# Queries and keys projected from the split layer-norm rows of the embedding, with 1/std applied behind the product

**Profiler page.** One profiled execution on the slowest core, in us unless ns is written; L12 is line 12 of the kernel. 1 busy time (PEld: TensorE's weight loads), 2 busy tenths in 40 slices (PEclk: granted clock), 3 DMA queues, 4 the chain that ended last, 5 costly groups with the idle time before them and its releaser, 6 DMA issues.

```text
span 1216.0 us, 21451 instructions
## 1 busy us (share of the span) xinstructions
PE 1114.4 (92%) x6372; PEld 658.9 (54%) x6372; DVE 856.9 (70%) x1984; ACT 722.6 (59%) x991; POOL 429.2 (35%) x455
## 2 busy tenths in 40 slices
PE   1987479999999999999999999999998779999998
PEld 0875324344444444444444444544433469999998
DVE  4877578787777877877778778777773275555662
ACT  0663214666766766676667667666667555555552
POOL 7763460230212202202123022121201177777773
PEclk9999667999999999999999999999999989999999
DMA  6226381224133152251342424413302212222211
GB/s 191 79 61 207 97 174 55 91 80 131 62 97 121 63 130 93 80 139 52 104 115 67 130 84 85 133 50 106 106 27 85 77 45 86 89 81 78 78 52 40
DMA packets 95424, 113.12 MB, mean 93 GB/s; under 512 B 14289, under 2 KB 82608, under 8 KB 95376
## 3 DMA queue, kind: packets, MB, share of 16 engines
q1 hardware_dynamic: 91408, 103.08, 29.8%
q0 software_dynamic: 3968, 9.44, 2.8%
HBM read 66.07 MB, written 44.04 MB: 91 GB/s over the span
## 4 chain that ended last, share of the span: by engine, by line
PE 74%; DVE 10%; POOL 6%; issue 5%; ACT 4%; DMA 1%; ACTq 0%; SPq 0%; DVEq 0%
PE ps L1117 15%; PE ps L1086 12%; PE ps L1104 9%; PE ps L1429 8%; PE ps L1439 6%; DVE mx L963 5%; PE ps L1070 5%; POOL tok L301 5%; PE ps L1138 4%; PE ps L1050 3%; PE ps L1441 3%; PE ps L1125 2%; ACT wide L867 1%; PE ps L639 1%; PE ps L1061 1%
## 5 line engine op out<-in xcount | busy, mean ns | idle before, releaser
L963 DVE TENSOR_REDUCE mx<-ps 128x1 f32<-128x512 f32 x768 | 503.0, 687 | 146.5 <-PE ps L1086 141.9
L867 ACT ACTIVATE wide<-ps 128x1024 f32<-128x1024 f32 x384 | 381.4, 1022 | 57.1 <-PE ps L1104 55.6
L1117 PE MATMUL ps<-wide,kaug 128*32 128x512 f32 x1536 | 184.7, 598 | 1.1 <-ACT wide L867 1.1
L1086 PE MATMUL ps<-k_even,q_even 96*128 96x512 bf16 x384 | 144.4, 402 | 5.6 <-DVE mx L963 4.4
L1086 PE MATMUL ps<-wide 96*128 96x512 bf16 x384 | 137.5, 383 | 4.6 <-DVE mx L963 2.6
L767 POOL TENSOR_TENSOR rstd<-ve,half 128x2 f32<-128x2 f32 x32 | 23.8, 745 | 323.9 <-DVE ve L943 323.9
L775 POOL TENSOR_TENSOR rest<-x,part 128x512 f32<-128x512 f32 x48 | 55.6, 1158 | 229.7 <-ACT part L842 229.7
L1359 ACT ACTIVATE wide<-ps,b 128x512 f32<-128x512 f32 x96 | 66.8, 696 | 99.1 <-PE ps L1429 99.1
L1328 POOL TENSOR_TENSOR act_lo<-wide,act_hi 128x512 fp32r<-128x512 f32 x96 | 121.8, 1301 | 4.2 <-ACT act_hi L1362 4.2
L1429 PE MATMUL ps<-zc,w0c 128*128 128x512 f32 x480 | 120.7, 404 | 2.2 <-DVE zc L653 2.2
L1104 PE MATMUL ps<-wide 98*128 98x512 bf16 x384 | 113.8, 379 | 3.1 <-ACT wide L867 3.1
(11 more groups left out here) (149 smaller groups left out, 1608.8 us busy)
## 6 DMA issues: line engine op xcount, KB each, us to landing
parts_d<-part SPq DMA_DIRECT2D x48, 384.0 KB, 2.6
wide<-parts_d SPq DMA_DIRECT2D x288, 64.0 KB, 2.6
q_even<-parts_d SPq DMA_DIRECT2D x144, 64.0 KB, 2.9
k_even<-parts_d SPq DMA_DIRECT2D x144, 64.0 KB, 3.0
h_d<-h SPq DMA_DIRECT2D x16, 384.0 KB, 2.8
y_d<-z_or_y SPq DMA_DIRECT2D x16, 384.0 KB, 2.7
lnxb<-lnx_d SPq DMA_DIRECT2D x15, 383.2 KB, 4.1
lnx_d<-wide POOLq DMA_DIRECT2D x8, 384.0 KB, 11.3
```

The costliest lines, as they stand in the source:

```text
L867: act.activation(E[:, u % 2, s % 4, :, :], ps[:, 2 * (s % 2):2 * (s % 2) + 2, :], ACT.Exp, scale=SCALE).then_inc(a_exp, 1)
L963: dve.tensor_reduce(mx[:, k % NT, k // NT:k // NT + 1], ps[:, 4 + k % 2, :], AX_X, ALU.max, negate=True).then_inc(v_mx, 1)
L1086: pe.matmul(ps[:, 4 + k % 2, :], qs[par][0:ST, h, t * P:(t + 1) * P], ks[par][0:ST, h, :], start=True, stop=True).then_inc(t_mx, 1)
L1117: last = pe.matmul(ps[32 * j:32 * j + 32, 6, :], kaug[par][:, t, 4 * (u // 2) + j, :], E[:, u % 2, j, i, :], start=(t == 0), stop=(t == NT ...
```

**Starting point.**

| stretch, us | TensorE busy (instructions) | VectorE | ScalarE | GpSimd | granted clock |
|---|---|---|---|---|---|
| whole span | 1114.4 (6372) | 856.9 | 722.6 | 429.2 | 0.97 |
| 120 to 150 | 12.87 (49) | 17.57 | 6.69 | 15.21 | 0.67 |
| 150 to 180 | 21.46 (55) | 23.21 | 4.78 | 18.66 | 0.67 |
| 300 to 800 | 492.19 (2890) | 390.23 | 346.58 | 101.86 | 1.00 |
| 900 to 950 | 46.06 (289) | 20.91 | 37.35 | 4.53 | 1.00 |
| 950 to 1216 | 249.37 (1439) | 146.83 | 134.90 | 174.62 | 0.98 |

**Reference program.**

```python
def reference(...):
    # embedding block: all batches share one trace, so it needs a pass over all tokens first
    tok = wte[input_ids]
    Q = ln(tok) @ W_proj.T;  V = tok @ W_val.T                  # 8 heads of 64
    trace = 0.99 * trace0 + 0.1 * einsum('bhip,bhiq->hpq', Q[:, :, :-2], V[:, :, 2:]) / denom
    V_ret = einsum('bhsp,hpq->bhsq', shift_by_one(Q), trace)
    h = V_ret_flat @ W_out.T                                    # = shifted ln(tok) @ M, M from W_proj, trace, W_out
    # attention
    z = (h - mean(h)) / sqrt(var(h) + eps)
    q, k = z @ w_q, z @ w_k
    w = softmax(q @ k.T * 192 ** -0.5);  h = h + (w @ k) @ w_out
    # network: W0 = w_fc * C0, W1 = w_proj * C1, nine masks mixed by alpha_e, alpha_r into C0, C1
    h = h + gelu(layernorm(h) @ W0.T + b0) @ W1.T + b1
```

**Change tried.** q and k are no longer projected from normalised rows. The centred weight (w_qk less its column means) is multiplied by M once (`token_fold`), so that lnx times the folded weight gives q and k up to the factor 1/std of each token. lnx is split into a high and a low fp32r part (`lnx_high`, `lnx_low`), which feed both h0 (now five fp32r products for a tile, in place of one in float32) and the projection. 1/std goes to memory and comes back as a row broadcast over the partitions (`store_rstd`, `load_rstd`); VectorE multiplies it in as it takes the projection out of PSUM (`scale`). The normalised rows, their eight transposes for a batch and the copies behind them are gone. The warm-up has an order of its own; the mixing of the last five masks and the products with the network's weights move to the last batch.

```diff
+MIX_AT = (0, 1, 2, 3, 4)
+HIGH_AT = (13, 14)
-NORM_AT = (5, 6)
...
+            def token_fold(pe):
+                pe.wait_ge(c_m, 8)
+                pe.wait_ge(v_wp, 6)
+                for i in range(2):
+                    for c in range(2):
+                        last = pe.matmul(N_ps[:, i, :], MT[:, c, i * P:(i + 1) * P], wqk_s[:, c, :],
+                                         start=(c == 0), stop=(c == 1))
+                last.then_inc(t_m, 1)
...
             def load_x(n):
-                wait_apart(sp, t_h0, 2 * n, passed)
-                sp.dma_start(lnxb[:, :, 1:S], lnx_d[bass.ds(n, 1), :, :, 0:S - 1].rearrange("o p c t -> (o p) c t")
-                             ).then_inc(d_x, 16)
+                wait_apart(sp, l_ll, 2 * n, passed)
+                rows = lnx_d[bass.ds(n, 1), :, 0:S - 1].rearrange("o d t -> (o d) t")
+                sp.dma_start(lnxf[:, 0, 1:S], rows[0:P, :]).then_inc(d_x, 16)
+                for half_at in (0, P // 2):
+                    sp.dma_start(lnxf[half_at:half_at + P // 2, 1, 1:S], rows[P:D, :]).then_inc(d_x, 16)
+
+            def store_rstd(n):
+                wait_apart(sp, p_r2, 2 * n + 2, passed)
+                sp.dma_start(rstd_d.rearrange("o (t p) -> p (o t)", p=P), rstd2[:, :],
+                             allow_slow_non_contiguous=True).then_inc(d_rs, 16)
+
+            def load_rstd(n):
+                wait_apart(sp, v_x, 3 * n, passed)
+                wait_apart(sp, d_rs, 16 * n + 16, passed)
+                sp.dma_start(rstd_b[:, :], rstd_d.to_broadcast([P, S])).then_inc(d_rb, 16)
...
                     store_h0(b + 2)
                 if ahead:
                     load_x(b + 3)
+                if front:
+                    store_rstd(b + 2)
+                    load_rstd(b + 2)
                 load_max(b, par, 1)
...
             load_sums(sp, 0, 0)
+            sp.wait_ge(p_w0, 2)
             sp.wait_ge(p_w0c, 1)
...
             def h0_tiles(n, i, t, bank=7):
-                for c in range(2):
-                    last = pe.matmul(ps[:, bank, t * D:(t + 1) * D],
-                                     lnxb[:, c, (2 * i + t) * P:(2 * i + t + 1) * P], M[:, c, :],
-                                     start=(c == 0), stop=(c == 1))
+                for j, (w, l_part) in enumerate(USES):
+                    last = pe.matmul(ps[:, bank, t * D:(t + 1) * D], lx[:, l_part, (2 * i + t) * P:(2 * i + t + 1) * P],
+                                     M_c[:, w, :], start=(j == 0), stop=(j == len(USES) - 1))
...
-            def z_transpose(n, c, bank=7):
-                width = (P, D - P)[c]
-                if c == 0:
-                    pe.wait_ge(v_z, NT * n + NT)
-                for t in range(NT):
-                    last = pe.transpose(ps[0:width, bank, t * P:(t + 1) * P], z[:, t, c * P:c * P + width], ident[:, :])
-                last.then_inc(t_zt, 1)
...
-                    last = pe.matmul(ps[:, bank, :], wqk_c[:, w, c * P:(c + 1) * P], zc0[:, z_part, :],
+                    last = pe.matmul(ps[:, bank, :], wqk_c[:, w, c * P:(c + 1) * P], lx[:, l_part, :],
...
+            def lnx_low(n):
+                pool.wait_ge(a_lh, 2 * n + 1)
+                pool.tensor_tensor(lx[:, 2, :], lnxf[:, 0, :], lx[:, 0, :].bitcast(F32), ALU.subtract).then_inc(l_ll, 1)
+                wait_apart(pool, l_ll, 2 * n + 1, passed)
+                pool.wait_ge(a_lh, 2 * n + 2)
+                pool.tensor_tensor(lx[P // 2:P, 1, :], lnxf[P // 2:P, 1, :], lx[P // 2:P, 1, :].bitcast(F32),
+                                   ALU.subtract).then_inc(l_ll, 1)
+                wait_apart(pool, l_ll, 2 * n + 2, passed)
...
+            def lnx_high(n, c):
+                act.wait_ge(d_x, 64 * (n + 1) if isinstance(n, int) and n < 2 else 48 * n + 32)
                 wait(act, t_pr, 3 * n)
-                act.copy(zc0[0:width, c, :], ps[0:width, bank, :]).then_inc(a_zh, 1)
+                act.copy(lx[:, c, :], lnxf[:, c, :]).then_inc(a_lh, 1)
...
+            def scale(n, c, bank=7):
+                dve.wait_ge(t_pr, 3 * n + c + 1)
+                if c == 0:
+                    dve.wait_ge(d_rb, 16 * n + 16)
+                    wait(dve, p_rest, 3 * n)
+                    wait(dve, t_kt, 2 * n)
+                dve.tensor_tensor(x[:, c, :], ps[:, bank, :], rstd_b[:, :], ALU.mult).then_inc(v_x, 1)
...
-                                normalise(b + 2, 0)
-                            if s == H0_AT[1] + 2 and front:
-                                normalise(b + 2, 1)
-                            if s in NORM_AT and front:
-                                z_low(b + 2, NORM_AT.index(s))
+                            if s in PROJECT_AT and front:
+                                scale(b + 2, PROJECT_AT.index(s))
...
+                            if s in MIX_AT and last:
+                                mix(dve, 4 + MIX_AT.index(s))
+                                if s == MIX_AT[-1]:
+                                    mix_end(dve)
```

The new warm-up on TensorE, after M; VectorE, ScalarE and GpSimd follow it:

```diff
-            pe.wait_ge(c_m, 7)
+            pe.wait_ge(v_mw, 2)
             for i in range(2):
                 for t in range(2):
-                    h0_tiles(0, i, t, bank=4 + i)
-            for c in range(2):
-                z_transpose(0, c, bank=6 + c)
+                    h0_tiles(0, i, t, bank=2 + i)
+            token_fold(pe)
+            pe.wait_ge(v_mw, 4)
             for c in range(3):
                 for k in range(2):
-                    project(0, c, k, bank=c)
-            sequence(-1, 1, main=False, first=True)
+                    project(0, c, k, bank=4 + c)
+            for c in range(2):
+                wait(pe, a_kt, c)
+                k_transpose(0, c)
+            pe.wait_ge(a_h0, 2)
+            for i in range(2):
+                for t in range(2):
+                    h0_tiles(1, i, t, bank=2 + i)
+            for c in range(3):
+                for k in range(2):
+                    project(1, c, k, bank=(0, 1, 6)[c])
+            for k in range(NT * LOTS[0][1]):
+                max_scores(0, 0, k)
+            pe.wait_ge(a_kt, 2)
+            max_transpose(0, 0)
+            for k in range(NT * LOTS[1][0], MAXIMA):
+                max_scores(0, 0, k)
+            pe.wait_ge(v_x, 6)
+            pe.wait_ge(a_h0, 4)
             pe.wait_ge(g_ones, 4)
             sequence(0, 0, first=True)
```

More of the change, by code:

```diff
@@ L86 @@
 MIX_STEPS = 17 + 9 + 1
+MIX_AT = (0, 1, 2, 3, 4)
+STORED_FIRST = 11
 RSQRT_SEED = 0x5F3759DF
@@ L258, in tower @@
             X_ps = ps[:, 0:TH // 2, 0:D]
-            M_ps = ps[0:C, 4:6, 0:D]
+            M_ps = ps[:, 4:6, 0:D]
+            MT_ps = ps[0:C, 6, :].rearrange("p (c n) -> p c n", c=2)
+            MT = U[:, :, 0:2 * P]
+            N_ps = ps[:, 0:2, 0:2 * D]
             def tile_of(t):
@@ L281, in token_sync, with load_here, store_lnx @@
                 sp.wait_ge(a_ln, 2 * NG)
-                sp.dma_start(lnxb[:, :, 1:S], lnx[:, :, 0:S - 1]).then_inc(d_x, 16)
-                for b in range(B // 2):
-                    sp.dma_start(lnx_d[b, :, :, :], lnx[:, :, b * S:(b + 1) * S]).then_inc(d_lnx[b // 4], 16)
+                load_here(sp, 0)
+                store_lnx(sp, range(STORED_FIRST))
+            def load_here(sp, n):
+                for to, at, c, frm, rows in LNX_PIECES:
+                    sp.dma_start(lnxf[at:at + rows, to, 1:S], lnx[frm:frm + rows, c, n * S:(n + 1) * S - 1]).then_inc(d_x, 16)
+            def store_lnx(sp, batches):
+                for b in batches:
+                    sp.dma_start(lnx_d[b, :, :].rearrange("(c p) t -> p c t", c=2), lnx[:, :, b * S:(b + 1) * S]).then_inc(d_lnx[b // 4], 16)
             def token_gpsimd(pool):
@@ L347, in token_vector @@
                 dve.memset(bcol[:, :, :], 0.0).then_inc(v_ch, 1)
+                dve.memset(mean[:, :], 1.0 / D).then_inc(v_ch, 1)
+                for w in (M_c, wqk_c):
+                    dve.memset(w[P // 2:P, 3, :].bitcast(F32), 0.0).then_inc(v_ch, 1)
                 mix_rooms(dve)
-                dve.wait_ge(v_ch, 3)
+                dve.wait_ge(v_ch, 6)
                 dve.wait_ge(d_const, 16 * 9)
@@ L357, in token_vector @@
                 dve.tensor_scalar(t0[:, :, :], t0[:, :, :], DECAY, None, ALU.mult).then_inc(v_wp, 1)
+                dve.wait_ge(t_bw, 2)
                 for c in range(2):
[L360 to L365, removed]
+                    dve.tensor_tensor(wqk_s[:, c, :], wqk_s[:, c, :], ps[0:C, 7, 0:2 * D], ALU.subtract).then_inc(v_wp, 1)
                 def statistics(r, k, it, i):
@@ L445, in token_tensor @@
                     last = pe.matmul(ps[0:C + 1, 6, :], bcol[:, c, :], wp[0:C, c, :], start=(c == 0), stop=(c == 1))
+                last.then_inc(t_bw, 1)
+                for c in range(2):
+                    last = pe.matmul(ps[0:C, 7, 0:2 * D], mean[:, :], wqk_s[:, c, :], start=(c == 0), stop=(c == 1))
                 last.then_inc(t_bw, 1)
@@ L654, in ffn_low, with load_rows @@
                                   ALU.subtract).then_inc(f_zl, 1)
```

(194 more changed lines are left out.)

114 lines of the change are left out of this document (49 added, 65 removed), and 2 rows, old and new, of the table MAX_AT.

**Outcome.** The kernel now needs 11.5% more time.

The changed kernel takes 1360.5 us (1358.3 to 1362.8, 4 runs) against 1220.6 us: a ratio of 1.115, 95% interval 1.113 to 1.117. The profiled execution took 1360.4 us, its span is 1358.7 us. I had forecast 1211 us.

A forecast was written before the change was run, and what follows sets the result against it. The prediction took TensorE to set the pace between the warm-up and the feed-forward network. It summed -9 us (batches), -8 (warm-up) and +8 (end) to 1211 us, range 1195 to 1232.

The forecast's parts named there:

- The failed step: In the fourteen pipelined batches, only TensorE's own instructions count; what VectorE, ScalarE and GpSimd gain or lose is hidden.
- the rival side: SyncE brings 1/std too late for step 8; VectorE stalls 2 us in each of fourteen batches, about 1239 us; slower 0.28.
- TensorE's own work (-9 us): Batches: eight transposes each removed, h0 as twenty short fp32r products; net 0.7 us less per batch, about 9 us in all.
- The warm-up (8 us earlier): Before the first scores: mask mixing leaves the chain, folding and the 1/std trip enter; first scores some 8 us earlier.
- The end (+8 us): Last batch: mask mixing, weight products and split delay SyncE's load of the last maxima to near 948 us; 8 us stall.

**Why the prediction was wrong.**

The main cause: every batch waits for 1/std to go to memory and back, and its store of 2 KB, in 512 pieces of 4 bytes, takes 7 to 9 us. With the trip left out for all batches but the first, the kernel took 1214.5 us in place of 1360.5; with the same store in 128 pieces of 16 bytes, on the same queue and at the same place, 1255.9 us; with those pieces and the issue moved from SyncE to ScalarE, early in the batch, 1218.3 us. The parts of the forecast, one by one:

- **The failed step: that in the batches only TensorE's own instructions count and the rest is hidden behind them.** It held for the arithmetic and failed for the trip of 1/std, which stands in the sum with nothing. I gave the late row to the rival side, with a chance of 0.28 for slower and a price of 2 us a batch, from SyncE's order alone. That mechanism was right and its size was off: a batch in the middle took 57.7 us, 9.7 us longer than without the trip (48.0). What was missing is the length of the store and of the load, for which the forecast has no time. The store landed in 8.1 us (median); only the delay of its issue (5.1 us in a batch read from the middle of the trace) was SyncE's order. Together with the load the row came 16.6 us after 1/std was computed, 7.3 us after the projection was done.
- **Slow clock behind the wait.** It stood in no term. The granted clock fell to 0.50 in the idle time and the next instructions ran at it: sixteen products of the values took 3.1 us against 1.9 us at full clock. Of the 9.7 us in a batch, 7.3 are the wait; for the other 2.4 the clock is enough, by an estimate: TensorE worked for 5.3 us at half of it, which loses 2.6 us.
- **TensorE's own work (-9 us).** Right in direction, a little short. By the forecast's own figures for a batch (1.36 us of transposes less, 0.59 us of h0 more) it should read 10.8 us over fourteen batches. Without the trip, fifteen batches took 714.6 us in place of 727.6: 13 us less. The short fp32r products cost 0.16 us each (52.1 us for 320), less than the 0.19 that I had taken, so that h0 became hardly dearer. The eight transposes had been busy for 20 us in fifteen batches; where the rest of that went was not taken apart.
- **The warm-up (8 us earlier).** Wrong, for the most part by the same cause. The first scores came 7.6 us later, since two trips stand in the chain there, one after the other, with stores of 8.4 and 10.3 us. With 16-byte pieces for both, the first scores came at 188.8 us, 3.3 us earlier than before the change. That is what the whole new order, with the masks out of the chain and the folding and two short trips in it, is worth; the other 4.7 us of the forecast did not come even so, and the parts were not taken apart.
- **The end (+8 us).** Right. TensorE waited 8.1 us in the last batch for the load of the maxima, which SyncE sends after the network's weights. The whole stretch became 11.4 us longer; part of the other 3.3 us is the lower clock behind the wait (two of the score products took 1.04 us, 0.60 at full clock), the rest was not taken apart.
- **The sum without the trip.** 1214.5 us measured, 1211 forecast. That it is so near is luck in part: the batches gained 4 us more than forecast, the end cost 3.6 us more, and with one slow trip still in its warm-up that kernel's first scores came 0.9 us later than before the change, not 8 us earlier (the execution whose trace gives these parts took 1217.1 us). The term that was not in the sum weighed 146 us.

On small pieces the Trainium skill ("DMA: Bandwidth & Descriptors", Specifications) says that a transfer needs 512 bytes at least for line rate, and that the engine reads, modifies and writes below that. The trace agrees that such pieces are dear, and adds that the cut still counts among pieces that are all below the limit: 8.1 us for 512 of 4 bytes, 2.9 us for 128 of 16. The same page ("Anatomy of one DMA") gives a fixed part of about 2 us plus bytes over bandwidth for transfers of GpSimd; by that rule, as an estimate, 2 KB would take 2.0 us in any form, and the 8.1 us measured on SyncE's queue are not in it.

**What to carry to other kernels.**

Look at the pieces of a transfer, not at its bytes alone, before it is put into the chain of every batch: a store that scatters single values of 4 bytes was nearly three times as long as the same bytes in pieces of 16 (8.1 against 2.9 us). Where a value is to make a trip through memory, add up when it is ready, when the issuing engine comes to it in its order, the store, the load, and when its reader needs it; here 5.1 us until the issue, 7.3 us of store and 4.3 us of load met a slack of 9.3 us. A late row costs more than the wait, since TensorE's clock falls in it.

**What the runs showed of the hardware that was not expected.**

- The slow store was no matter of bandwidth. In a batch from the middle of the changed kernel's trace the store of 1/std is issued at 558.6 us, the last of its packets (a piece as the DMA engines move it) is recorded at 560.4, with 9 ns of its own, and the store lands at 565.7. The stretch between (us; busy us and instructions of TensorE, its weight loads, VectorE, ScalarE and GpSimd; granted clock, DMA share, GB/s):

```profile
560.50:565.50 5.00, 3.13 (x14) 1.45 (x12) 2.27 (x4) 1.75 (x2) 0.00 (x0) 1.00 0.00 0
```

  What the store waits for in these 5 us the trace does not show.
- The bytes moved give no warning: 113.1 MB before, 119.5 MB after, with 4-byte and with 16-byte pieces. The count of packets shows them: 23,633 under 512 bytes with 4-byte pieces, 17,489 with 16-byte pieces, a difference of 16 times 384.
- A queue of its own did not help the small pieces, and it hurt others. Issued by ScalarE, whose queue is otherwise idle in the batches, the load behind the store left 10.4 us after it (median of fourteen), issued by SyncE 8.1 us. Beside the 512 pieces on ScalarE's queue, SyncE's store of h took 9.9 us (median); beside 128 pieces of 16 bytes on the same queue, 3.6 us.
- TensorE's clock did not come back with the work: in the same batch it fell to 0.50 at 566.0 us, in the wait, and stayed there until 576.2, although TensorE was busy again from 570.9 us on (4.1 of the 5 us from 570 to 575).
